# Flamingo gated cross-attention and quantised FFN on one core: half of the first FFN layer's scaled products kept in PSUM, their middle tap on ScalarE, and new orders of work

## The chip, the core and the metric

One core of a Trainium2 chip runs the whole program. Its engines are TensorE (PE), VectorE (DVE), ScalarE (ACT), GpSimd (POOL) and SyncE (SP, which here only issues DMAs). Each engine runs its own instructions in order, and semaphores tie them together. The metric is the device time of one launch in microseconds (us), lower is better.

## What is computed

There are 32 independent batch items of 256 tokens and 512 channels. Cut to what matters:

```python
x = x + tanh(g_xattn) * xattn(ctx, layernorm(x))      # 8 heads of 64, keys and values from ctx and x
x = x + tanh(g_ffn) * ffn(layernorm(x))

def ffn(x, w1, conv_w, conv_b, w2):
    h = bit_linear(x, w1)                             # 512 -> 2048; x rounded to 8 bit by token, w to -1, 0, 1
    h = depthwise_conv1d(h, conv_w, conv_b)           # 3 taps along the tokens, by channel, zero at both ends
    h = silu(h)
    return bit_linear(h, w2)                          # 2048 -> 512
```

The change lies in the product and the convolution between the two linear layers.

## The kernel before

The program is a software pipeline over the batch items. Each engine has a function `iteration(t, par)`, which is unrolled for t = 0 to 36 and calls the steps of several items at once: `live(t, 3)` stands ahead of a step of item t - 3. The order of the calls in each `iteration` is written out in the file; it was found by a search outside of it and is the only thing that sets the order on an engine. One turn of all five functions is one batch item, called a period below.

The attention of an item: the context and the normalised x are transposed into banks (`ctxT`, `xT`), scaled by ACT into `zT` and split into a high and a low half of 16 bit, `kvT_h` by ACT and `kvT_l` by POOL (`kv_lo`). PE makes `k`, `q` and `v` (three matmuls for each product of split numbers). Each comes out of its bank as a high half by ACT (`k_hi_`, `q_hi_`, `v_hi_`) and a low half by DVE (L1111). The attention goes in 8 units (4 pairs of heads by 2 tiles of 128 queries). For a unit `sim` fills the one pair of score banks, `scores_max` takes the negative maximum on DVE (L1084), `exp` on ACT (L782) empties the banks. The probabilities are split too, the high half by ACT, the low half by DVE for units 0, 2, 3, 5, 7 (`probs_lo`, L1099) and by POOL for 1, 4, 6 (`probs_lo_pool`, L1417, after `probs_split` on ACT, L806). SP issues the transposing DMAs of both halves, `pv` multiplies by v, `out_hi` and `out_lo` (L1105) split the output, `wo` projects it, and `residual` (L1128) adds x.

The FFN of an item: DVE finds the scale of each token (`first_scale`), ACT rounds (L873), DVE casts to bf16 (`first_cast`, L1148), SP issues a transposing DMA, and PE makes `f1(b, j)` for j = 0 to 7: 8 matmuls (L633) that fill one bank with two channel tiles c = 2j and 2j + 1 of 128 channels by 256 tokens. Then, for each unit j:

- `product(b, j)` on DVE (L1163) multiplies the bank by the token scales `dq1` and writes `u` in SBUF, a ring of four places with a zero column at both ends. The bank is free after it.
- `middle_tap(b, j)` on POOL (L1387) writes y = u * w1 + bias, one instruction for each channel tile.
- `taps(b, j)` on DVE (L1169, L1173) adds the left and the right tap into y, four instructions.

ACT makes silu of four tiles at a time (`silu`, L860), DVE takes the maxima (`channel_max`, L1182), a transpose on PE and `second_scale` give the scales, POOL multiplies (`hidden_scaled`, L1404, four of 128x1024 an item), DVE rounds to bf16 (`second_quant`, L1154), PE makes `f2` (L642), and `result` (L1200) adds it to the residual, which SP stores.

PSUM has eight banks: two hold the scores, one the attention's output, and five (`gen`) go round by the table `USES`. A use takes the next of the five banks, and its entry names the semaphore and the count by which its last reader is done; the step that uses the same bank next waits for that. `y` and `u` are parts of one large tile, `late`, so all three convolution steps appear as `late<-late` or `late<-gen` in rows.

Of the kernel before, what the change touches and what calls it, by code (L numbers as in the profile page):

```python
# [29 lines left out]
P = 128  # L30
# [3 lines left out]
TT = S // P  # L34
# [20 lines left out]
def build(nc, x, ctx_in, g_xattn, g_ffn, Wq, Wkv, Wout, gm, bm, gl, bl, w1, conv_w, conv_b, w2, out):  # L55
    with ExitStack() as stack:
# [91 lines left out]
        class sig:  # L148
# [87 lines left out]
            tap1_done = sem("tap1_done")  # L236
            tap0_done = sem("tap0_done")
# [27 lines left out]
        def due(count):  # L265
# [6 lines left out]
            ("d1", 0, 4, sig.dq1_ready, 1, 1), ("k", 2, 2, sig.k_lo, DT, 3), ("f1", 0, 4, sig.u_ready, FCH, 1),  # L272
            ("f1", 1, 4, sig.u_ready, FCH, 2), ("f1", 2, 4, sig.u_ready, FCH, 3), ("f1", 3, 4, sig.u_ready, FCH, 4),
            ("f1", 4, 4, sig.u_ready, FCH, 5), ("ctxT", 0, 1, sig.zT_ready, 8, 2), ("ctxT", 1, 1, sig.zT_ready, 8, 4),
            ("v", 2, 2, sig.v_lo, KT, 3), ("f1", 5, 4, sig.u_ready, FCH, 6), ("k", 3, 2, sig.k_lo, DT, 4),
            ("f2", 0, 5, sig.out_ready, TT, 1), ("q", 1, 2, sig.q_lo, 2, 2), ("f1", 6, 4, sig.u_ready, FCH, 7),
            ("v", 3, 2, sig.v_lo, KT, 4), ("f1", 7, 4, sig.u_ready, FCH, 8), ("f2", 1, 5, sig.out_ready, TT, 2),
            ("xT", 0, 1, sig.zT_ready, 8, 6), ("xT", 1, 1, sig.zT_ready, 8, 8), ("wo", 0, 3, sig.x1_ready, TT, 1),
            ("wo", 1, 3, sig.x1_ready, TT, 2), ("v", 0, 1, sig.v_lo, KT, 1), ("v", 1, 1, sig.v_lo, KT, 2),
            ("k", 0, 1, sig.k_lo, DT, 1), ("amax", 0, 4, sig.am2_ready, 1, 1), ("q", 0, 1, sig.q_lo, 2, 1),  # L280
            ("s2", 0, 4, sig.sc2_ready, 1, 1), ("k", 1, 1, sig.k_lo, DT, 2), ("pad", 29, None, None, 0, 0),
# [38 lines left out]
        DU, PU = (0, 2, 3, 5, 7), (1, 4, 6)  # L320

# [18 lines left out]
        def _(sp):  # L340
# [74 lines left out]
            def iteration(t, par):  # L415
# [6 lines left out]
                if live(t, 4):  # L422
                    quant_transpose(t - 4)
                if live(t, 3):
                    transpose_hi(t - 3, 5)
                    transpose_lo(t - 3, 5)
                    transpose_hi(t - 3, 6)
                    transpose_lo(t - 3, 6)
                    load_residual(t - 3)
                if live(t, 0):  # L430
                    load_ctx(t)
                if live(t, 3):
                    transpose_hi(t - 3, 7)
# [31 lines left out]
        def _(pe):  # L465
# [1016 lines left out]
```

## Time and profile before

| | us |
|---|---|
| median of 3 runs (2260.94 to 2267.36) | 2265.16 |
| profiled execution, its own time | 2272.29 |
| span of its instructions | 2270.5 |
| PE busy | 2036.0 |
| DVE busy | 2100.9 |
| ACT busy | 1647.2 |
| POOL busy | 1193.1 |
| mean granted clock of TensorE, share of full speed | 0.956 |

The page sums each engine's busy time over the span. Its list of groups gives, for each line and form, the count, the busy time, the mean of one instruction in ns and the idle time ahead of it with what ended it. The timeline lists instructions of one engine by start; rows of the same kind are merged, with their time together. Instructions on one engine overlap in the records by about 0.08 us at their ends. A stall that an engine suffers inside an instruction shows as a longer instruction, not as idle time.

### The profile page before, as it was taken

The numbers are of one execution on the slowest core, as the hardware profiler recorded it, in microseconds if no ns is written. First come the engines' busy times: TensorE is split into PE (matmuls) and PEld (weight loads), VectorE is DVE, ScalarE is ACT, GpSimd is POOL, SyncE is SP. The second block draws the span as 40 slices with busy tenths as digits, with TensorE's granted clock in tenths as the row PEclk, the third lists the DMA queues.
The fourth block names the chain that finished last, engine by engine and source line by source line (L and its number), as shares of the span: only waits on it lengthen the run. The fifth ranks groups of instructions, "written<-read, shape, count | busy, mean of one in ns | idle before, by whom it ended". The sixth has DMA issues, their size and how long they took to land.

```text
span 2270.5 us, 42544 instructions
## 1 busy us (share of the span) xinstructions
PE 2036.0 (90%) x13896; PEld 1134.8 (50%) x13896; DVE 2100.9 (93%) x3603; ACT 1647.2 (73%) x3242; POOL 1193.1 (53%) x1256
## 2 busy tenths in 40 slices
PE   0889899999999999989999999998999999999755
PEld 0455455555555555555555555554555555555432
DVE  2688999999999999999999999999999999999986
ACT  2858687877777877767777877777787777787530
POOL 1324565555565545556565555564555556554354
PEclk9999999999999999999999999999999999999877
DMA  6436454455455535445554554455445545553420
GB/s 214 111 69 118 84 111 97 92 108 103 97 104 107 112 73 108 102 85 117 108 108 90 102 108 99 93 112 101 96 93 108 103 94 108 107 100 67 86 56 19
DMA packets 621752, 225.13 MB, mean 99 GB/s; under 512 B 584672, under 2 KB 584672, under 8 KB 621024
## 3 DMA queue, kind: packets, MB, share of 16 engines
q1 hardware_dynamic: 618928, 214.04, 46.7%
q10 hardware_dynamic: 2608, 8.39, 1.0%
q8 instruction: 114, 1.87, 0.3%
q14 instruction: 102, 0.84, 0.1%
HBM read 62.96 MB, written 16.78 MB: 35 GB/s over the span
## 4 chain that ended last, share of the span: by engine, by line
PE 61%; DVE 18%; issue 11%; ACT 6%; DMA 1%; SPq 1%; POOL 0%; DVEq 0%; POOLq 0%; ACTq 0%
PE gen L470 12%; PE gen L471 12%; PE gen L472 12%; PE gen L642 9%; PE pv_ps L535 5%; PE sim_ps L519 5%; PE gen L633 4%; DVE p_split L1099 4%; DVE late L1154 2%; DVE late L1163 2%; DVE k_l L1111 2%; ACT probs L782 2%; ACT xq L873 1%; ACT k_h L841 1%; PE gen L547 1%
## 5 line engine op out<-in xcount | busy, mean ns | idle before, releaser
L782 ACT ACTIVATE probs<-sim_ps,nmax 128x512 f32<-128x512 f32 x512 | 347.5, 685 | 194.5 <-DVE nmax L1084 127.0
L1387 POOL TENSOR_SCALAR late<-late,cw,cb 128x256 f32<-128x256 f32 x512 | 341.4, 678 | 205.7 <-issue 194.4
L1410 POOL TENSOR_TENSOR kvT_l<-zT,kvT_h 128x512 f16<-128x512 f32 x128 | 156.2, 1232 | 447.5 <-ACT kvT_h L835 447.5
L1404 POOL TENSOR_TENSOR late<-late,sc 128x1024 f32<-128x1024 f32 x128 | 334.0, 2631 | 71.2 <-ACT sc L866 71.2
L1084 DVE TENSOR_REDUCE nmax<-sim_ps 128x2 f32<-128x1024 f32 x256 | 311.1, 1215 | 44.1 <-PE sim_ps L519 42.4
L1099 DVE SCALAR_TENSOR_TENSOR p_split<-probs,rinv,p_split 128x512 f16<-128x512 f32 x320 | 307.3, 1002 | 2.2 <-ACT p_split L794 1.9
L1417 POOL TENSOR_TENSOR p_split<-probs,p_split 128x1024 f16<-128x1024 f32 x96 | 220.7, 2299 | 164.7 <-ACT p_split L806 164.3
L794 ACT ACTIVATE p_split<-probs,rinv 128x512 f16<-128x512 f32 x320 | 212.7, 714 | 103.6 <-DVE rinv L1091 103.4
L633 PE MATMUL gen<-xqT,wT 128*128 128x256 bf16 x2048 | 255.0, 276 | 24.1 <-DVE k_l L1111 16.2
L470 PE MATMUL gen<-wkv_h,kvT_h 128*128 128x512 f16 x512 | 214.3, 419 | 64.3 <-DVE late L1163 64.3
L642 PE MATMUL gen<-wT,late 128*128 128x512 bf16 x1024 | 253.2, 387 | 15.3 <-DVE late L1154 7.7
L633 PEld LDWEIGHTS gen<-xqT,wT 128*128 128x128 bf16 x2048 | 192.6, 99 | 95.4 <-issue 57.4
L1173 DVE SCALAR_TENSOR_TENSOR late<-late,cw 128x256 f32<-128x256 f32 x512 | 230.0, 491 | 0.0
L1169 DVE SCALAR_TENSOR_TENSOR late<-late,cw 128x256 f32<-128x256 f32 x512 | 228.7, 488 | 0.0
L470 PE MATMUL gen<-kvT_h,wkv_h 128*128 128x512 f16 x512 | 198.4, 387 | 19.6 <-DVE v_l L1111 18.2
L471 PE MATMUL gen<-wkv_l,kvT_h 128*128 128x512 f16 x512 | 213.7, 417 | 0.0
L472 PE MATMUL gen<-wkv_h,kvT_l 128*128 128x512 f16 x512 | 209.6, 409 | 0.0
L535 PE MATMUL pv_ps<-pT,v_h 128*64 128x256 f16 x2048 | 194.9, 278 | 5.2 <-DMA pT<-p_split 3.7
L471 PE MATMUL gen<-kvT_l,wkv_h 128*128 128x512 f16 x512 | 197.5, 386 | 0.0
L472 PE MATMUL gen<-kvT_h,wkv_l 128*128 128x512 f16 x512 | 197.4, 386 | 0.0
L1163 DVE TENSOR_TENSOR late<-gen,dq 128x512 f32<-128x512 f32 x256 | 173.3, 678 | 6.9 <-PE gen L633 6.7
L860 ACT ACTIVATE late<-late 128x1024 f32<-128x1024 f32 x128 | 148.3, 1159 | 40.7 <-DVE late L1173 34.5
(131 smaller groups left out, 4601.0 us busy)
## 6 DMA issues: line engine op xcount, KB each, us to landing
cin<-in_ctx SPq DMA_DIRECT2D x32, 512.0 KB, 5.0
xin<-in_x SPq DMA_DIRECT2D x32, 512.0 KB, 3.9
late<-in_x SPq DMA_DIRECT2D x32, 512.0 KB, 4.0
out<-late SPq DMA_DIRECT2D x64, 256.0 KB, 2.2
pT<-p_split SPq DMA_TRANSPOSE x512, 3.3
late<-in_L_ffn_w ACTq DMA_DIRECT2D x1, 4096.0 KB, 18.1
wT<-in_L_xattn_Wkv SPq DMA_DIRECT2D x1, 2048.0 KB, 16.5
late<-in_L_ffn_w ACTq DMA_DIRECT2D x1, 2048.0 KB, 10.0
```

Of the source, the lines that this page charges most:

```text
L470: nc.tensor.matmul(ps, lh, rh, start=(i == 0), stop=False)
L471: nc.tensor.matmul(ps, lh, rl, start=False, stop=False)
L472: mm = nc.tensor.matmul(ps, ll, rh, start=False, stop=(i == n - 1))
L535: mm = nc.tensor.matmul(pv_ps[DH * h:DH * h + DH, 0:S], vv[:, k, kt, c:c + DH], pT[:, pair % 2, hl, KT * h + kt, :], start=(kt == 0 and i ...
L633: mm = nc.tensor.matmul(bank("f1", j)[:, i * S:(i + 1) * S], w1T[:, d, c], xqT[:, d, :], start=(d == 0), stop=(d == DT - 1))
L642: mm = nc.tensor.matmul(bank("f2", j), hq[:, c // 2, j * P:(j + 1) * P, c % 2], w2T[:, c, :], start=(c == 0), stop=(c == CT - 1))
L782: nc.scalar.activation(probs[:, s % 2, h, :], sim_ps[:, s % SIMS, h, :], ACT.Exp, bias=nmax[:, s % 2, h:h + 1], scale=1.0, accum_out=psums ...
L1084: nc.vector.tensor_reduce(nmax[:, s % 2, :], sim_ps[:, s % SIMS, :, :], AX.X, ALU.max, negate=True).then_inc(sig.max_ready, 1)
L1099: lo = nc.vector.scalar_tensor_tensor(p_split[:, s % 2, 1, part], probs[:, s % 2, h, :], rinv[:, s % 2, h:h + 1], p_split[:, s % 2, 0, par ...
L1173: nc.vector.scalar_tensor_tensor(y[:, c, :], u[:, j % 4, c % 2, 2:S + 2], cw[:, c, 2:3], y[:, c, :], ALU.mult, ALU.add) \
L1387: nc.gpsimd.tensor_scalar(y[:, c, :], u[:, j % 4, c % 2, 1:S + 1], cw[:, c, 1:2], cb[:, c:c + 1], ALU.mult, ALU.add) \
L1404: nc.gpsimd.tensor_tensor(silus(i), silus(i), rows(), ALU.mult) \
```

## The change

Units j = 0, 2, 4, 6 of the first layer take a new way, units 1, 3, 5, 7 keep the old one. For the new way DVE multiplies the bank by the token scales in place (`product_in_bank`), ACT reads the bank and writes y = bank * w1 + bias (`centre_tap`, two instructions), and DVE adds the outer taps with the bank as their source (`taps_from_bank`). A bank has no zero columns, so these cover 255 tokens each. The bank is held until the last of these taps: its entry in `USES` waits for `conv_ready`, where it waited for `u_ready`. The numbers of instructions on DVE stay as they were; 8 an item go from POOL to ACT.

All five orders and the table `USES` are new. The items' labels moved by one in several places (`f1(t - 4)` is now `f1(t - 3)` on PE), as the cut between two turns lies elsewhere; the order of an item's steps among themselves is what counts.

```diff
             tap1_done = sem("tap1_done")
+            centre_done = sem("centre_done")
...
-            ("d1", 0, 4, sig.dq1_ready, 1, 1), ("k", 2, 2, sig.k_lo, DT, 3), ("f1", 0, 4, sig.u_ready, FCH, 1),
+            ("f1", 0, 3, sig.conv_ready, CT, 2), ("v", 2, 1, sig.v_lo, KT, 3), ("f1", 1, 3, sig.u_ready, FCH, 2),
...
+        AJ, PJ = (0, 2, 4, 6), (1, 3, 5, 7)
...
+            def centre_tap(b, j):
+                if due(4 * (b - 1) + min((j + 1) // 2, 3) + 1):
+                    act.wait_ge(sig.hq_ready, 4 * (b - 1) + min((j + 1) // 2, 3) + 1)
+                act.wait_ge(sig.u_ready, FCH * b + j + 1)
+                for c in (2 * j, 2 * j + 1):
+                    nc.scalar.activation(y[:, c, :], bank("f1", j)[:, c % 2 * S:(c % 2 + 1) * S], ACT.Identity,
+                                         bias=cb[:, c:c + 1], scale=cw[:, c, 1:2]).then_inc(sig.centre_done, 1)
...
+            def dq_rows():
+                return dq1[:, :].rearrange("p (o n) -> p o n", o=1).broadcast_to([P, 2, S])
...
             def taps(b, j):
-                dve.wait_ge(sig.tap1_done, CT * b + 2 * j + 2)
+                dve.wait_ge(sig.tap1_done, 2 * (len(PJ) * b + PJ.index(j) + 1))
...
+            def product_in_bank(b, j):
+
+                dve.wait_ge(sig.f1_psum, FCH * b + j + 1)
+                dve.wait_ge(sig.dq1_ready, b + 1)
+                ps = bank("f1", j).rearrange("p (c n) -> p c n", c=2)
+                nc.vector.tensor_tensor(ps, ps, dq_rows(), ALU.mult).then_inc(sig.u_ready, 1)
+
+            def taps_from_bank(b, j):
+                ps = bank("f1", j).rearrange("p (c n) -> p c n", c=2)
+                dve.wait_ge(sig.centre_done, 2 * (len(AJ) * b + AJ.index(j) + 1))
+                for c in (2 * j, 2 * j + 1):
+                    nc.vector.scalar_tensor_tensor(y[:, c, 1:S], ps[:, c % 2, 0:S - 1], cw[:, c, 0:1], y[:, c, 1:S], ALU.mult, ALU.add) \
+                        .then_inc(sig.tap0_done, 1)
+                for c in (2 * j, 2 * j + 1):
+                    dve.wait_ge(sig.tap0_done, CT * b + c + 1)
+                    nc.vector.scalar_tensor_tensor(y[:, c, 0:S - 1], ps[:, c % 2, 1:S], cw[:, c, 2:3], y[:, c, 0:S - 1], ALU.mult, ALU.add) \
+                        .then_inc(sig.conv_ready, 1)
...
                 if live(t, 2):
+                    transpose_hi(t - 2, 0)
                     transpose_lo(t - 2, 0)
                 if live(t, 5):
                     store(t - 5, 0, 1 - par)
+                    store(t - 5, 1, 1 - par)
                 if live(t, 2):
                     transpose_hi(t - 2, 1)
-                if live(t, 5):
-                    store(t - 5, 1, 1 - par)
-                if live(t, 0):
-                    load_x(t)
```

Three places of the new orders follow, from the middle of the program. On PE, before: the five first f1 units of an item (`x40`, 8 matmuls each) stand in one row, between a key projection (L470 to L472) and a score unit (L519).

```order
L470 MATMUL gen<-kvT_h,wkv_h 128x512
L471 MATMUL gen<-kvT_l,wkv_h 128x512
L472 MATMUL gen<-kvT_h,wkv_l 128x512
L633 MATMUL gen<-xqT,wT 128x256 x40
L519 MATMUL sim_ps<-k_h,q_h 128x512 x2
L519 MATMUL sim_ps<-k_l,q_h 128x512 x2
```

PE now: f1(2) and f1(3) of an item (L635), with a projection ahead of them, score unit 1 between them and the output's `pv` (L537) behind.

```order
L472 MATMUL gen<-kvT_h,wkv_h 128x512
L473 MATMUL gen<-kvT_l,wkv_h 128x512
L474 MATMUL gen<-kvT_h,wkv_l 128x512
L635 MATMUL gen<-xqT,wT 128x256 x8
L521 MATMUL sim_ps<-k_h,q_h 128x512 x2
L521 MATMUL sim_ps<-k_l,q_h 128x512 x2
L521 MATMUL sim_ps<-k_h,q_l 128x512 x2
L635 MATMUL gen<-xqT,wT 128x256 x8
L537 MATMUL pv_ps<-pT,v_h 64x256 x2
```

What moved: the run of five units is broken up, with matmuls of other steps between each two of units 0 to 3.

On DVE, before: the low halves of unit 5 (L1099), the first products (L1163), and two roundings (L1154) between them.

```order
L1099 SCALAR_TENSOR_TENSOR p_split<-probs,rinv,p_split 128x512 x2
L1163 TENSOR_TENSOR late<-gen,dq1 128x2x256
L1111 SCALAR_TENSOR_TENSOR k_l<-gen,k_h 128x512
L1163 TENSOR_TENSOR late<-gen,dq1 128x2x256
L1154 TENSOR_SCALAR late<-late 128x1024 x2
L1105 SCALAR_TENSOR_TENSOR oT_l<-pv_ps,oT_h 128x256
L1163 TENSOR_TENSOR late<-gen,dq1 128x2x256
```

DVE now, from the same low halves (L1125) on: roundings are L1180, the product in place L1210, the old product L1192, and the taps from the bank L1216 and L1220.

```order
L1125 SCALAR_TENSOR_TENSOR p_split<-probs,rinv,p_split 128x512 x2
L1180 TENSOR_SCALAR late<-late 128x1024
L1137 SCALAR_TENSOR_TENSOR q_l<-gen,q_h 128x512
L1210 TENSOR_TENSOR gen<-gen,dq 128x512
L1180 TENSOR_SCALAR late<-late 128x1024
L1110 TENSOR_REDUCE nmax<-sim_ps 128x2
L1192 TENSOR_TENSOR late<-gen,dq 128x2x256
L1131 SCALAR_TENSOR_TENSOR oT_l<-pv_ps,oT_h 128x256
L1216 SCALAR_TENSOR_TENSOR late<-gen,cw,late 128x255 x2
L1220 SCALAR_TENSOR_TENSOR late<-gen,cw,late 128x255 x2
```

What moved: roundings stand apart, and the taps of unit 0 follow its product after four instructions, where all of units 0 to 3 had their products first.

On POOL, before: three scalings of the hidden units (L1404), the low half of unit 6 (L1417), the middle tap of unit 0 (L1387), the fourth scaling.

```order
L1404 TENSOR_TENSOR late<-late,sc 128x2x2x256 x3
L1417 TENSOR_TENSOR p_split<-probs,p_split 128x1024
L1387 TENSOR_SCALAR late<-late,cw,cb 128x256 x2
L1404 TENSOR_TENSOR late<-late,sc 128x2x2x256
L1374 TENSOR_SCALAR xve<-xmv 128x2
```

POOL now: the same steps are L1450, L1463 and L1433, and the low half ahead of the first scalings is that of unit 4.

```order
L1463 TENSOR_TENSOR p_split<-probs,p_split 128x1024
L1450 TENSOR_TENSOR late<-late,sc 128x2x2x256 x2
L1463 TENSOR_TENSOR p_split<-probs,p_split 128x1024
L1450 TENSOR_TENSOR late<-late,sc 128x2x2x256 x2
L1433 TENSOR_SCALAR late<-late,cw,cb 128x256 x2
L1420 TENSOR_SCALAR xve<-xmv 128x2
```

What moved: the low half of unit 6 stands in the middle of the four scalings, and the middle tap behind them, now of unit 1.

## Rows read from the trace of the kernel before

**Rows 1.** The page: busy time by engine, and the chain's shares.

```profile
PE 2036.0 (90%) x13896; PEld 1134.8 (50%) x13896; DVE 2100.9 (93%) x3603; ACT 1647.2 (73%) x3242; POOL 1193.1 (53%) x1256
...
PE 61%; DVE 18%; issue 11%; ACT 6%; DMA 1%; SPq 1%; POOL 0%; DVEq 0%; POOLq 0%; ACTq 0%
```

**Rows 2.** Windows between casts of xq: us, busy PE, PEld, DVE, ACT, POOL.

```profile
639.90:704.80 64.90, 62.06 (x432) 34.75 (x431) 62.93 (x114) 50.73 (x103) 36.95 (x40) 0.97 0.53 102
...
1169.00:1233.90 64.90, 62.06 (x432) 34.75 (x431) 62.94 (x114) 50.76 (x103) 36.96 (x40) 0.97 0.50 103
...
769.60:840.80 71.20, 63.50 (x433) 35.07 (x432) 68.37 (x114) 51.74 (x103) 42.01 (x42) 0.96 0.46 93
```

**Rows 3.** Waits of DVE and PE from 1104.2 to 1169: us, times, longest.

```profile
DVE nmax L1084 <- PE sim_ps L519: 1.0, 1, 1.0
DVE am L1187 <- PE gen L605: 0.3, 1, 0.3
...
PE gen L470 <- DVE late L1163: 2.2, 1, 2.2
PE gen L633 <- DVE k_l L1111: 0.7, 1, 0.7
```

**Rows 4.** Timeline of DVE: start, us of the row together, instruction, count.

```profile
1002.06 1.40 DVE L1099 SCALAR_TENSOR_TENSOR p_split<-probs,rinv,p_split 128x512 f16<-128x512 f32 x2
...
1042.09 0.71 DVE L1154 TENSOR_SCALAR late<-late 128x1024 bf16<-128x1024 f32 x1
...
1056.06 1.04 DVE L1169 SCALAR_TENSOR_TENSOR late<-late,cw 128x256 f32<-128x256 f32 x2
...
1109.31 3.63 DVE L1099 SCALAR_TENSOR_TENSOR p_split<-probs,rinv,p_split 128x512 f16<-128x512 f32 x2
...
1114.66 3.54 DVE L1154 TENSOR_SCALAR late<-late 128x1024 bf16<-128x1024 f32 x2
```

**Rows 5.** Timeline of POOL, the same stretch.

```profile
1110.24 2.15 POOL L1417 TENSOR_TENSOR p_split<-probs,p_split 128x1024 f16<-128x1024 f32 x1 [0.38 <-ACT p_split L806]
```

**Rows 6.** Timeline of PE, behind its wait of 2.18 us.

```profile
1119.66 0.63 PE L471 MATMUL gen<-wkv_l,kvT_h 128*128 128x512 f16 x1
1120.09 0.63 PE L472 MATMUL gen<-wkv_h,kvT_l 128*128 128x512 f16 x1
...
1122.58 0.38 PE L472 MATMUL gen<-wkv_h,kvT_l 128*128 128x512 f16 x1
```

**Rows 7.** Groups by line and form: count, busy us, mean ns, idle before.

```profile
L1084 DVE TENSOR_REDUCE nmax<-sim_ps 128x2 f32<-128x1024 f32 x256 | 311.1, 1215 | 44.1 <-PE sim_ps L519 42.4
...
L1169 DVE SCALAR_TENSOR_TENSOR late<-late,cw 128x256 f32<-128x256 f32 x512 | 228.7, 488 | 0.0
L1163 DVE TENSOR_TENSOR late<-gen,dq 128x512 f32<-128x512 f32 x256 | 173.3, 678 | 6.9 <-PE gen L633 6.7
...
L1200 DVE SCALAR_TENSOR_TENSOR late<-gen,d,late 128x512 f32<-128x512 f32 x64 | 47.4, 740 | 6.9 <-PE gen L642 6.9
...
L824 ACT ACTIVATE zT<-gen,affine 128x256 f32<-128x256 f32 x256 | 129.4, 566 | 19.4 <-PE gen L547 19.3
...
L879 ACT ACTIVATE dq<-gen 128x256 f32<-128x256 f32 x32 | 11.9, 371 | 1.6 <-PE gen L611 1.6
...
L1387 POOL TENSOR_SCALAR late<-late,cw,cb 128x256 f32<-128x256 f32 x512 | 341.4, 678 | 205.7 <-issue 194.4 <-DVE late L1163 9.8 <-DVE late L1154 1.6
L1404 POOL TENSOR_TENSOR late<-late,sc 128x1024 f32<-128x1024 f32 x128 | 334.0, 2631 | 71.2 <-ACT sc L866 71.2
```

**Rows 8.** The chain in order of time: start, us, what.

```profile
1125.04 0.76 PE sim_ps L519 x6
1125.79 0.98 PE gen L633 x8
1126.77 0.22 PE gen L470
```

**Rows 9.** The cast of xq: min/median/max ns, first and last start.

```profile
L1148 DVE CAST xq<-xq x32: 399/584/1489, 187.1 to 2208.4; 128x1024 bf16<-128x1024 int16 x32
```

More of the change, by code:

```diff
@@ new lines, in iteration @@
+                if live(t, 4):
+                    probs_hi(t - 4, 7)
+                if live(t, 3):
+                    k_hi_(t - 3, 3)
+                    probs_hi(t - 3, 0)
+                if at(t, 4):
+                    tanh_of_gates()
+                if live(t, 3):
+                    exp(t - 3, 1)
+                if live(t, 4):
+                    out_hi(t - 4, 2)
+                if live(t, 2):
+                    x_norm(t - 2)
+                if live(t, 3):
+                    v_hi_(t - 3, 3, 1 - par)
+                    sums_scale(t - 3, 1)
@@ new lines, in iteration @@
+                if live(t, 5):
+                    centre_tap(t - 5, 2)
+                if live(t, 2):
+                    kv_hi(t - 2, 1)
+                if at(t, 2):
+                    load_w1a()
+                if live(t, 3):
+                    exp(t - 3, 2)
+                    q_hi_(t - 3, 1)
+                    probs_split(t - 3, 1)
+                if live(t, 2):
+                    kv_affine(t - 2, 2)
+                if live(t, 5):
+                    centre_tap(t - 5, 4)
+                if live(t, 4):
+                    out_hi(t - 4, 3)
@@ new lines, in iteration @@
+                if live(t, 2):
+                    kv_affine(t - 2, 3)
+                    kv_hi(t - 2, 2)
+                if live(t, 3):
+                    sums_scale(t - 3, 2)
+                if live(t, 2):
+                    kv_hi(t - 2, 3)
+                if at(t, 2):
+                    magnitudes(0)
+                if live(t, 3):
+                    exp(t - 3, 3)
+                if live(t, 5):
+                    centre_tap(t - 5, 6)
+                if live(t, 3):
+                    probs_hi(t - 3, 2)
@@ new lines, in iteration @@
+                if live(t, 5):
+                    silu(t - 5, 0)
+                if live(t, 3):
+                    sums_scale(t - 3, 3)
+                if live(t, 2):
+                    v_hi_(t - 2, 0, par)
+                if live(t, 5):
+                    silu(t - 5, 1)
+                    silu(t - 5, 2)
+                    silu(t - 5, 3)
+                if live(t, 3):
+                    exp(t - 3, 4)
+                    probs_hi(t - 3, 3)
+                    sums_scale(t - 3, 4)
@@ L1220, in iteration @@
+                if at(t, 2):
+                    mean_unit(0)
+                if at(t, 3):
+                    take_magic(2)
+                if live(t, 4):
+                    taps(t - 4, 1)
+                    product(t - 4, 3)
                 if live(t, 3):
[L1221 to L1222 removed]
+                    out_lo(t - 3, 2)
                 if live(t, 2):
[L1224 to L1226 removed]
```

612 lines of the change are left out of this document (276 added, 336 removed).

## The prediction

> **What bounds the kernel now.** I read the shares of the engines and of the chain that ended last [rows 1], then the steady part in stretches [rows 2], who waits for whom in one of them [rows 3], the order of time of DVE, POOL and PE there [rows 4 to 6], and last the prices of the forms [rows 7]. The reader is to see that no single engine is the bound. DVE is busy 93% and PE 90% of the span, and 61% of the chain is PE, 18% DVE [rows 1]. A batch item takes 64.85 us: from one cast of xq to the next it is 64.9 us or a little less, with DVE busy 62.9, PE 62.0, ACT 50.7 and POOL 36.9 [rows 2].
>
> DVE's 64.85 us fall into three parts. Real waits are 1.3 us: 1.0 for PE's scores, 0.3 for the transposed channel maxima [rows 3]. Second come stalls inside instructions. A pair of low halves of the probabilities (L1099) takes 1.40 us at 1002.06 but 3.63 us at 1109.31, where POOL starts a subtraction of 2.15 us at 1110.24. A rounding (L1154) takes 0.71 us at 1042.09, but two take 3.54 us at 1114.66, beside a multiplication of POOL (L1404, 2.63 us) [rows 4, 5, 7]. These two cost 2.2 and 2.1 us. Smaller ones beside POOL's middle taps, such as a pair of taps of 1.04 us at 1056.06 where two of 0.48 are the rule [rows 4, 7], add an estimated 0.8 us. Together DVE stands still behind POOL for 5.1 us a period. The rest, 64.85 - 1.3 - 5.1 = 58.4 us, is its own work with its gaps.
>
> PE's 64.85 us hold two waits: 2.2 us ahead of a v projection whose bank a product on DVE has yet to empty, and 0.7 us ahead of an f1 unit [rows 3]. After the first the matmuls start 0.43 us apart (1119.66, 1120.09), while they are 0.22 us apart in the chain at 1126.77 [rows 6, 8]: TensorE went on at 1.2 GHz of its two levels, 1.2 and 2.4 GHz, after it had stood idle for 2.2 us. Until 1122.58 [rows 6] eight matmuls are dearer by 0.21 us each, 1.7 us in all. PE's own work is then 64.85 - 2.9 - 1.7 = 60.3 us. The two engines hold each other: DVE is held by POOL just where PE issues five f1 units in a row and needs DVE's products to free the banks for what follows.
>
> **The change, part by part.** *Middle taps 0, 2, 4, 6 go from POOL to ACT.* POOL loses 8 instructions of 678 ns (L1387), 5.4 us an item [rows 7]; it was not the bound, but each is a reader of SBUF beside DVE. ACT gains 8 of 128x256 out of PSUM with scale and bias from SBUF. The nearest row is L824, the same form, 566 ns; without the two vectors L879 takes 371 ns [rows 7]. That bounds the eight by 3.0 and 4.5 us, and I take 4.5, as the form is the same. ACT rises from 50.7 to 55.2 us. It runs in order, so an exponential may stand behind a tap; the cover is its idle time, 14 us of 64.85 before, about 7 after.
>
> *Products in place and taps out of the bank.* The trace has no DVE instruction that writes PSUM. The same multiplication to SBUF takes 678 ns (L1163), and DVE's instructions on 512 elements that read a bank lie between this and 740 ns (L1200) [rows 7]. I take no difference; the bounds for the four of an item are -0.3 and +0.3 us. The 16 bank taps read y and the weight from SBUF, the product from PSUM. The nearest rows are L1200 (PSUM, SBUF, a vector: 740 ns for 512) and the undisturbed L1099 (two from SBUF, a vector: 1.40 us for two) [rows 4, 7]. They agree within 0.05 us, so I take nothing here either; with the 62 ns between L1163 and L1200 as the error either way the bounds are -1.0 and +1.0 us for 16.
>
> These rows show no dearer PSUM side. The Trainium skill (VectorE: DVE Perf Modes, the section on the TRN2 errata) has a rule that speaks against the change: a VectorE instruction out of PSUM pays some 62 cycles more than one out of SBUF. By that, an estimate from the page, 16 taps would cost 1.0 us an item and the sum below would shrink by some 29 us. L1200 beside L1099 speaks against it.
>
> *What the taps free.* In the trace, what POOL holds up has two sides in SBUF (L1099, the taps) or is a rounding from SBUF to SBUF (L1154). L1163 and L1200, which read a bank, have means of 678 and 740 ns over all their runs [rows 7]. So half the taps can now lie beside POOL's long subtractions at no cost. The Trainium skill (SBUF — State Buffer, Who interferes with whom) states this division: one SBUF input is free, two are shared with GpSimd's reads, and the second to come is blocked outright. The trace agrees, with 3.63 against 1.40 us.
>
> *The new order.* On PE f1 units no longer stand five in a row. Between f1(0) and f1(3) lie two projections (12 matmuls of 0.22 us each), two score units of 0.76 and two f1 units of 0.98 us [rows 8]: 5.2 + 1.5 + 2.0 = 8.7 us. In it DVE has two products, a maximum of 1.2 us, an output half (no longer than a product) and the four taps of unit 0, 0.68 x 3 + 1.2 + 4 x 0.48 = 5.2 us [rows 7], and ACT two centre taps. The bank of unit 0 is now held until its last tap, not only to its product, and f1(3) waits for that. I walked once round the new orders with the durations of the rows, with PE's transposes of the maxima as zero. One projection and one score unit later, at 3.4 us, come the second scales; POOL multiplies two parts (4.2 to 9.4 us), waits for ACT's split of unit 6, subtracts from 11.3 to 13.5, and multiplies the others until 18.8. DVE's low halves of unit 5 (from 9.5) and its first rounding (10.9) fall into POOL's idle time; its second rounding (12.7) meets the subtraction and stands 0.8 to 2.2 us. The subtractions on the kv tiles near 28 and 38 us meet bank taps and maxima. I take 2.9 us of stalls for 5.1, and 1.2 us of waits for 1.3: 58.4 + 2.9 + 1.2 = **62.5 us** a period. PE's 60.3 us then leave 2.2 us of waits, in smaller pieces, mostly without the fall of the clock. The cover is thin at two places: the bank of unit 0 comes free about 1 us ahead of f1(3), that of unit 4 about 1.3 us ahead of f1(7).
>
> SP's order moves too: both stores stand together ahead of the high half of unit 1, the load of x behind unit 3. What they wait for comes some microseconds before it is needed in the walk, so they count nothing. The casts of xq run from 187.1 to 2208.4 us [rows 9], and of their 31 intervals 28 count as steady: 28 x (64.85 - 62.5) = 66 us. Four periods are 5 to 7 us longer, the one from 769.6 takes 71.2 us with DVE busy for 68.4 [rows 2], 23 us in all: a shift of DVE against POOL adds stalls there. The result now stands about 1 us further ahead of the residual that reuses its buffer, which makes such shifts rarer; I count half, 11 us. Weight setup, fill and drain I count at nothing, with 15 us either way. Sum: 2272.3 - 66 - 11 = 2195 us against the profiled run. The median of before lies 7.1 us under that run, so the forecast is **2188 us**; with the bounds of the forms (1.3 us a period), of the stalls and of the fill it is 2145 to 2240.
>
> **The rivals.** *The stalls only move.* A stall shifts everything behind it; if DVE meets POOL's long instructions as often as before, 5.1 us, the period stays near 64.8 and the time at 2265 us. For it: the stalls hang on shifts of a microsecond, as the long periods show. Against it: half the taps can't stall now. Chance 0.12. *ACT becomes late: the slower side.* The centre tap of unit 0 stands ahead of exp(0) on ACT, and the bank, the taps and f1(3) hang on it. It decides once ACT's queue runs more than 1 us behind my walk. Then PE waits at f1(3) or f1(7); a wait like that of before costs 2.2 us and 1.7 us for the clock [rows 3, 6]. At one place the period is 62.5 + 3.9 = 66.4 us, and 28 x 1.55 = 43 us more make 2308 us; at both it is some 2400. For it: ACT goes from 78% to 88% of a period. Against it: in the walk ACT is in time. Chance 0.22. *PE alone is left.* If DVE meets next to no stall the period is PE's 60.3 us and 0.3 more: 2265 - 28 x 4.25 - 22 = 2124 us. Chance 0.06, since two engines filled that far rarely fit.
>
> **How the numbers follow.** The forecast has 0.60, the moved stalls 0.12, the late ACT 0.22, PE alone 0.06. The range of 2140 to 2285 us holds the forecast, the unchanged case and the mild end of the late ACT; outside are PE alone and most of the late ACT, under 0.2 with the forecast's edges. A measurement of this kernel can tell 0.3%, 7 us, from no change. Faster by more: 0.60 + 0.06 + 0.01 = 0.67; within: 0.11; slower: 0.22.
>
> **What would show it.** Steady stretches of 62 to 63 us; POOL near 31.5 and ACT near 55 us in each; bank taps (L1216, L1220) near 480 ns, products in place (L1210) near 680, centre taps (L868) near 566; fewer L1125 and L1180 above 2 us; PE's wait of 2.2 us gone. Wrong would be: bank taps near 550 ns, PE waiting at f1 for a tap (L1220), exponentials late behind L868, or as many long L1125 and L1180 as before.

## The result, and the profile after

| | before | after |
|---|---|---|
| median of the runs, us | 2263.18 (2260.94 to 2267.36, 4 runs) | 2111.05 (2109.36 to 2112.94, 4 runs) |
| ratio, 95% interval | | 0.9312 (0.9288 to 0.9336) |
| profiled execution, its own time, us | 2272.3 | 2111.5 |
| mean granted clock of TensorE | 0.956 | 0.982 |

The change saves 6.9%. That is faster than the forecast of 2188 us and outside the range, which ended at 2140.

The page of after, busy time by engine (compare [rows 1]):

```profile
PE 1976.9 (94%) x13834; PEld 1116.6 (53%) x13896; DVE 1967.1 (93%) x3603; ACT 1757.1 (83%) x3498; POOL 972.2 (46%) x1000
```

DVE has the same 3603 instructions and 134 us less busy time: what went is standing still, not work. Most of it stood on two lines of before:

```profile
L1099 DVE SCALAR_TENSOR_TENSOR p_split<-probs,rinv,p_split 128x512 f16<-128x512 f32 x320 | 307.3, 1002 | 2.2 <-ACT p_split L794 1.9 <-issue 0.3
...
L1154 DVE TENSOR_SCALAR late<-late 128x1024 bf16<-128x1024 f32 x128 | 162.9, 1293 | 3.6 <-POOL late L1404 3.6
```

With their means of now, 740 and 1012 ns (L1125 and L1180 below), the low halves give (1002 - 740) x 320 = 84 us and the roundings (1293 - 1012) x 128 = 36 us. The taps had 488 and 491 ns where they have 474 or less now, and give the small rest. So the stalls that went were not on taps; experiment 4 shows what the bank is needed for.

Windows between casts of xq, as in [rows 2], columns as there:

```profile
974.40:1035.20 60.80, 60.45 (x429) 34.16 (x430) 59.43 (x113) 54.26 (x109) 30.06 (x31) 1.00 0.55 110
1035.20:1095.90 60.70, 60.40 (x428) 34.17 (x430) 59.41 (x112) 54.27 (x109) 29.76 (x31) 1.00 0.55 109
1399.90:1460.60 60.70, 60.38 (x429) 34.18 (x430) 59.33 (x112) 54.31 (x109) 30.07 (x31) 1.00 0.57 108
```

A period takes 60.7 us where it took 64.9. PE is busy for 60.4 of them, at a granted clock of 1.00 (2.4 GHz), and DVE for 59.4. The longest waits of PE and DVE in the second window, against [rows 3], in us, times, longest ("issue" is a wait for nothing that the profile shows):

```profile
DVE late L1154 <- issue: 0.5, 1, 0.5
PE gen L613 <- DVE k_l L1137: 0.2, 1, 0.2
DVE nmax L1110 <- PE sim_ps L521: 0.2, 1, 0.2
```

PE's waits of 2.2 and 0.7 us are gone. So is the spell at 1.2 GHz behind the first of them.

The groups by line and form, DVE, then ACT and POOL (count, busy us, mean ns, idle before), for [rows 7]:

```profile
L1125 DVE SCALAR_TENSOR_TENSOR p_split<-probs,rinv,p_split 128x512 f16<-128x512 f32 x320 | 224.2, 740 | 5.4 <-ACT p_split L801 5.1 <-issue 0.3
L1180 DVE TENSOR_SCALAR late<-late 128x1024 bf16<-128x1024 f32 x128 | 129.3, 1012 | 6.6 <-POOL late L1450 6.6
L1202 DVE SCALAR_TENSOR_TENSOR late<-late,cw 128x256 f32<-128x256 f32 x256 | 111.4, 474 | 0.0
...
L1220 DVE SCALAR_TENSOR_TENSOR late<-gen,cw,late 128x255 f32<-128x255 f32 x256 | 110.2, 471 | 0.0
L1216 DVE SCALAR_TENSOR_TENSOR late<-gen,cw,late 128x255 f32<-128x255 f32 x256 | 109.3, 467 | 0.7 <-ACT late L868 0.7
L1210 DVE TENSOR_TENSOR gen<-gen,dq 128x512 f32<-128x512 f32 x128 | 87.5, 684 | 0.1
...
L868 ACT ACTIVATE late<-gen,cb,cw 128x256 f32<-128x256 f32 x256 | 132.0, 578 | 27.7 <-DVE gen L1210 27.7
...
L1433 POOL TENSOR_SCALAR late<-late,cw,cb 128x256 f32<-128x256 f32 x256 | 155.1, 614 | 231.9 <-issue 216.7
```

The prices of the new instructions are those of the nearest rows: bank taps 467 and 471 ns beside 474 for a tap from SBUF, the product in place 684 for 678, the centre tap 578 for 566. That the stalls went can be read from the timeline of DVE in the same window:

```profile
1044.36 1.46 DVE L1180 TENSOR_SCALAR late<-late 128x1024 bf16<-128x1024 f32 x1
...
1048.70 0.86 DVE L1220 SCALAR_TENSOR_TENSOR late<-gen,cw,late 128x255 f32<-128x255 f32 x2
...
1050.14 0.86 DVE L1180 TENSOR_SCALAR late<-late 128x1024 bf16<-128x1024 f32 x1
...
1060.29 0.84 DVE L1216 SCALAR_TENSOR_TENSOR late<-gen,cw,late 128x255 f32<-128x255 f32 x2
...
1068.80 0.87 DVE L1220 SCALAR_TENSOR_TENSOR late<-gen,cw,late 128x255 f32<-128x255 f32 x2
...
1092.54 1.08 DVE L1165 TENSOR_SCALAR un<-am 128x2 f32<-128x2 f32 x1
```

and of POOL beside it:

```profile
1043.13 2.14 POOL L1463 TENSOR_TENSOR p_split<-probs,p_split 128x1024 f16<-128x1024 f32 x1 [2.67 <-DMA pT<-p_split]
1045.22 5.24 POOL L1450 TENSOR_TENSOR late<-late,sc 128x1024 f32<-128x1024 f32 x2
...
1060.10 2.27 POOL L1456 TENSOR_TENSOR kvT_l<-zT,kvT_h 128x512 f16<-128x512 f32 x2
...
1068.90 2.27 POOL L1456 TENSOR_TENSOR kvT_l<-zT,kvT_h 128x512 f16<-128x512 f32 x2 [0.48 <-ACT kvT_h L842]
...
1091.46 2.13 POOL L1463 TENSOR_TENSOR p_split<-probs,p_split 128x1024 f16<-128x1024 f32 x1 [5.26 <-ACT p_split L813]
```

In this window bank taps lie beside the second two scalings of POOL (from 1045.22) and beside both pairs of kv subtractions, at 0.84 to 0.87 us a pair, which is their undisturbed price. Three stalls are left: the rounding of 1.46 us (0.8 above the 0.7 of [rows 4]), the next of 0.86 (0.2), and L1165, whose shortest run takes 0.17, with 1.08 (0.9): 1.9 us a period where there were 5.1.

**Where 160.8 us went** (2272.3 - 2111.5). The cast of xq now runs

```profile
L1174 DVE CAST xq<-xq x32: 415/417/429, 186.1 to 2050.0; 128x1024 bf16<-128x1024 int16 x32
```

where it ran from 187.1 to 2208.4 [rows 9]: 157.4 us less. Of the 31 intervals the first 28 give 28 x (64.85 - 60.7) = 116 us as steady periods. Another 16 us come from three long ones of 71.1, 70.2 and 71.5 that have no counterpart now: 18 us above 64.85, less 2 for uneven intervals of either run (mainly 64.2 and 63.3 before; 58.5, 61.7 and 61.0 after). The last three fall from 70.1 + 68.4 + 51.0 to 60.7 + 56.9 + 46.4: 25.5 us. The head gives 1.0, the drain 2.4.

### The profile page after: what moved, and what is told of

Read it like the earlier page. It is cut to its first block and busy times, and to the rows that moved or that the text cites. A ratio compares the mean times of both kernels' runs of the same rounds, so it can differ in the third digit from the quotient of the medians.

```text
span 2109.7 us, 42478 instructions
## 1 busy us (share of the span) xinstructions
PE 1976.9 (94%) x13834; PEld 1116.6 (53%) x13896; DVE 1967.1 (93%) x3603; ACT 1757.1 (83%) x3498; POOL 972.2 (46%) x1000
## 3 DMA queue, kind: packets, MB, share of 16 engines
q8 instruction: 114, 1.87, 0.4%
## 5 line engine op out<-in xcount | busy, mean ns | idle before, releaser
L1463 POOL TENSOR_TENSOR p_split<-probs,p_split 128x1024 f16<-128x1024 f32 x96 | 212.8, 2217 | 357.7 <-ACT p_split L813 319.9
L1450 POOL TENSOR_TENSOR late<-late,sc 128x1024 f32<-128x1024 f32 x128 | 321.1, 2530 | 101.2 <-ACT sc L881 101.2
L635 PE MATMUL gen<-xqT,wT 128*128 128x256 bf16 x2048 | 264.7, 276 | 12.8 <-DVE late L1220 8.4
L1433 POOL TENSOR_SCALAR late<-late,cw,cb 128x256 f32<-128x256 f32 x256 | 155.1, 614 | 231.9 <-issue 216.7
L644 PE MATMUL gen<-wT,late 128*128 128x512 bf16 x962 | 243.0, 385 | 11.3 <-DVE late L1180 7.7
L635 PEld LDWEIGHTS gen<-xqT,wT 128*128 128x128 bf16 x2048 | 191.9, 99 | 94.9 <-issue 54.6
L1125 DVE SCALAR_TENSOR_TENSOR p_split<-probs,rinv,p_split 128x512 f16<-128x512 f32 x320 | 224.2, 740 | 5.4 <-ACT p_split L801 5.1
L472 PE MATMUL gen<-wkv_h,kvT_h 128*128 128x512 f16 x512 | 195.9, 383 | 2.3 <-DVE wT L1080 2.3
L472 PE MATMUL gen<-kvT_h,wkv_h 128*128 128x512 f16 x512 | 195.0, 381 | 0.8 <-ACT zT L831 0.7
L473 PE MATMUL gen<-wkv_l,kvT_h 128*128 128x512 f16 x512 | 195.3, 381 | 0.0
L474 PE MATMUL gen<-wkv_h,kvT_l 128*128 128x512 f16 x512 | 195.3, 381 | 0.0
L537 PE MATMUL pv_ps<-pT,v_h 128*64 128x256 f16 x2048 | 194.2, 277 | 0.6 <-DMA pT<-p_split 0.6
L644 PEld LDWEIGHTS gen<-wT,late 128*128 128x128 bf16 x1024 | 98.3, 99 | 112.1 <-issue 17.9
L868 ACT ACTIVATE late<-gen,cb,cw 128x256 f32<-128x256 f32 x256 | 132.0, 578 | 27.7 <-DVE gen L1210 27.7
## 6 DMA issues: line engine op xcount, KB each, us to landing
late<-in_L_ffn_w ACTq DMA_DIRECT2D x1, 2048.0 KB, 10.6
```

The source lines that it names most:

```text
L472: nc.tensor.matmul(ps, lh, rh, start=(i == 0), stop=False)
L473: nc.tensor.matmul(ps, lh, rl, start=False, stop=False)
L474: mm = nc.tensor.matmul(ps, ll, rh, start=False, stop=(i == n - 1))
L537: mm = nc.tensor.matmul(pv_ps[DH * h:DH * h + DH, 0:S], vv[:, k, kt, c:c + DH], pT[:, pair % 2, hl, KT * h + kt, :], start=(kt == 0 and i ...
L635: mm = nc.tensor.matmul(bank("f1", j)[:, i * S:(i + 1) * S], w1T[:, d, c], xqT[:, d, :], start=(d == 0), stop=(d == DT - 1))
L644: mm = nc.tensor.matmul(bank("f2", j), hq[:, c // 2, j * P:(j + 1) * P, c % 2], w2T[:, c, :], start=(c == 0), stop=(c == CT - 1))
```

## The experiments

Each has its median in us and the ratio to before with its 95% interval. Theory A: DVE's stalls behind POOL made the period of before, and the new orders together with the bank as the source of half the taps removed them. Rival B: the new orders alone did it (no five f1 units in a row). Rival C: the load moved from POOL to ACT did it. Then come experiments on what bounds the kernel now, and on the long periods.

**1. Before, with POOL's long instructions short.** Most stalls go, orders and way stay.

```diff
+                n = S if b < 2 else S // 8
-                nc.gpsimd.tensor_tensor(silus(i), silus(i), rows(), ALU.mult) \
+                nc.gpsimd.tensor_tensor(silus(i)[:, :, :, 0:n], silus(i)[:, :, :, 0:n], rows()[:, :, :, 0:n], ALU.mult) \
...
+                n = 4 * S if b < 2 else S // 2
-                nc.gpsimd.tensor_tensor(p_split[:, s % 2, 1, :], ...
+                nc.gpsimd.tensor_tensor(p_split[:, s % 2, 1, 0:n], ...
```

> The kernel before, but from the third item on POOL's scalings of the hidden units cover an eighth of their tokens and its low halves of the probabilities an eighth of their elements (the rest of these values is left as it is); orders and waits are those of before. If DVE's stalls behind POOL's long instructions are what made the period 64.85 us, DVE has 58.4 + 1.3 us left, PE's 60.3 us become the bound, and the time is about 2125 us. If it was the run of five f1 units and its banks, the period stays over 64 us and the time over 2240 us.

Measured: 2088.32, 0.9223 (0.9173 to 0.9274), lower than either expected. A window:

```profile
1200.00:1260.10 60.10, 60.10 (x434) 34.47 (x432) 58.60 (x112) 50.46 (x102) 24.55 (x40) 1.00 0.59 111
```

PE is filled, and the clock stays at 1.00. DVE's busy time falls from 62.9 to 58.6 us. In before's steady period neither PE nor DVE waits for POOL's results [rows 3], so what the cut frees is the time in which DVE stood. With five f1 units in a row the old order reaches 60.1 us once DVE hardly stands still. What follows: the stalls were worth up to 175 us (8.5 of them lie behind the last cast, where POOL's scalings stand on the path), and PE's 2.9 us of waits and its 1.7 us at 1.2 GHz were their consequence. That run of units cost nothing by itself.

**2. After, with the same cut.**

> The changed kernel with the same cut of POOL's instructions. If PE is the bound there (busy 60.4 of 60.74 us), it stays within 0.5% of 2111 us although DVE loses 1.9 us of stalls. If the stalls still count, it gains up to 1.9 us a period, to about 2058 us.

Measured: 2080.92, 0.919 (0.9149 to 0.9231), 1.4% under after, where at most 0.5% was expected with PE as the bound. Its steady periods are 60.3 us, 0.4 less; 28 of them are 11 of the 30 us. The first interval (56.8 for 58.5), the last three (60.1 + 56.2 + 42.4 for 60.7 + 56.9 + 46.4) give another 7, and 10.6 lie behind the last cast (49.1 us for 59.7), where POOL's scalings stand on the path (experiment 11). The 1.9 us of stalls that are left cost 0.4 a period.

**3. The new orders with the old way for all units.** Products go to `u`, all taps read it, all middle taps are on POOL, those of units 0, 2, 4, 6 beside their neighbours'.

```diff
-            ("f1", 0, 3, sig.conv_ready, CT, 2),
+            ("f1", 0, 3, sig.u_ready, FCH, 1),
...
-                nc.vector.tensor_tensor(ps, ps, dq_rows(), ALU.mult).then_inc(sig.u_ready, 1)
+                product(b, j)
...
             def taps_from_bank(b, j):
...
+                taps(b, j)
...
+                    middle_tap(t - 3, 0)
```

> The new orders with the old way for all units: every product goes to u in SBUF, all middle taps run on POOL (0 and 2 placed behind the subtraction of unit 6 and ahead of tap 3, 4 and 6 ahead of 5 and 7), banks are free after the product. If the order alone makes the gain, the time is within 1% of 2111 us. If the taps' freedom from POOL makes it, stalls come back: DVE has 58.4 us of its own, 1.3 of waits and 3 to 5 of stalls, 62.7 to 64.7 us a period, 2170 to 2230 us.

Measured: 2374.03, 1.0481 (1.0421 to 1.0542), slower than before, so both expectations missed it. The taps of this kernel, by line:

```profile
L1190 DVE SCALAR_TENSOR_TENSOR late<-late,cw 128x256 f32<-128x256 f32 x512 | 382.8, 786 | 2.2 <-POOL late L1414 1.9
L1194 DVE SCALAR_TENSOR_TENSOR late<-late,cw 128x256 f32<-128x256 f32 x512 | 320.3, 664 | 0.0
```

Against 474 ns that is (312 + 190) x 512 = 257 us of stalls, 8 a period. The orders put the taps of the even units just where POOL is busy. Rival B falls; with another placement of the four middle taps this kernel might be better, which wasn't tried.

**4. The new orders, middle taps on ACT, but all taps from SBUF.** The difference to after is where 4 products an item go, and so the source of 16 taps (and of ACT's middle taps); banks are free after the product, earlier than in after.

```diff
-                    nc.scalar.activation(y[:, c, :], bank("f1", j)[:, c % 2 * S:(c % 2 + 1) * S], ACT.Identity,
+                    nc.scalar.activation(y[:, c, :], u[:, j % 4, c % 2, 1:S + 1], ACT.Identity,
...
-                nc.vector.tensor_tensor(ps, ps, dq_rows(), ALU.mult).then_inc(sig.u_ready, 1)
+                product(b, j)
...
-                    nc.vector.scalar_tensor_tensor(y[:, c, 1:S], ps[:, c % 2, 0:S - 1], cw[:, c, 0:1], ...
+                    nc.vector.scalar_tensor_tensor(y[:, c, :], u[:, j % 4, c % 2, 0:S], cw[:, c, 0:1], ...
```

> The new orders with the even middle taps on ScalarE, but the products go to u in SBUF, and ScalarE and the outer taps read u; banks are free after the product. If it is only POOL's relief and the order that count, it is within 0.5% of 2111 us. If the bank as a source keeps taps out of POOL's way, a period is 1 to 3 us longer, 2140 to 2200 us.

Measured: 2330.19, 1.0293 (1.0246 to 1.034), 219 us above after and far over the 2140 to 2200 expected. Its groups on DVE, where L1212 is the even units' first tap, L1125 the low halves and L1180 the roundings:

```profile
L1212 DVE SCALAR_TENSOR_TENSOR late<-late,cw 128x256 f32<-128x256 f32 x256 | 249.9, 1016 | 0.2 <-ACT late L868 0.2
L1125 DVE SCALAR_TENSOR_TENSOR p_split<-probs,rinv,p_split 128x512 f16<-128x512 f32 x320 | 224.1, 740 | 5.5 <-ACT p_split L801 5.2 <-issue 0.3
...
L1180 DVE TENSOR_SCALAR late<-late 128x1024 bf16<-128x1024 f32 x128 | 120.3, 942 | 6.6 <-POOL late L1446 6.6
```

So the new orders free the low halves (740 ns for 1002) and much of what the roundings lost (942 for 1293), bank taps or not; in experiment 3 the same two have 754 and 932 ns. In exchange they lay taps beside POOL. The four lines of taps have 1016, 613, 684 and 472 ns here, and (542 + 139 + 210 - 2) x 256 = 228 us is 7.1 us a period, where this kernel's period of 68.1 us is 7.4 longer than after's. Its timeline of DVE, where L1212 and L1216 are the even units' taps:

```profile
1031.24 2.55 DVE L1212 SCALAR_TENSOR_TENSOR late<-late,cw 128x256 f32<-128x256 f32 x2
...
1035.89 2.74 DVE L1202 SCALAR_TENSOR_TENSOR late<-late,cw 128x256 f32<-128x256 f32 x2
...
1084.28 3.02 DVE L1212 SCALAR_TENSOR_TENSOR late<-late,cw 128x256 f32<-128x256 f32 x2
```

and of POOL:

```profile
1031.05 2.46 POOL L1452 TENSOR_TENSOR kvT_l<-zT,kvT_h 128x512 f16<-128x512 f32 x2
1035.60 2.36 POOL L1459 TENSOR_TENSOR p_split<-probs,p_split 128x1024 f16<-128x1024 f32 x1 [2.09 <-ACT p_split L813]
...
1081.55 5.47 POOL L1446 TENSOR_TENSOR late<-late,sc 128x1024 f32<-128x1024 f32 x2
```

The first pair begins 0.2 us into POOL's pair and ends 0.3 us behind it, at 1033.79. The third begins within the second scaling and ends at 1087.30, where POOL is done at 1087.02. At the same places the bank taps of after take 0.84 to 0.87. The Trainium skill (SBUF — State Buffer, Who interferes with whom) has it that a VectorE instruction which needs the port shared with GpSimd is blocked outright while the other holds it; the trace agrees, with 3.02 us against 0.87. Rival C gives 44 us in these orders (2374 to 2330, experiment 3 and this one), and leaves the kernel slower than before. Taps moved to ACT in the orders of before, with `u` as the source, were not tried.

**5. The same with POOL short.** As experiment 4, with the cuts of experiment 1 and POOL's kv low halves cut to an eighth of the tokens.

> The kernel whose even middle taps run on ScalarE out of SBUF (2330 us, 68.1 us a period), with POOL's scalings, low halves of the probabilities and low halves of the kv tiles cut to an eighth from the third item on. If all of its loss against the changed kernel is DVE's stalls on taps with two sides in SBUF, it comes back to 60.3 to 61 us a period, 2080 to 2110 us. If the ring u or ScalarE's reads of SBUF cost, it stays above 62 us, over 2150 us.

Measured: 2086.51, 0.919 (0.9167 to 0.9213), as expected, and 6 us above experiment 2. So nearly all that experiment 4 loses is lost behind POOL; `u` and the SBUF source by themselves cost little.

**6. The new way in the old orders**, for units 0 and 7 only, whose taps stand nearest to their products there.

```diff
-            ("f1", 0, 4, sig.u_ready, FCH, 1)
+            ("f1", 0, 4, sig.conv_ready, CT, 2)
...
-            ("f1", 7, 4, sig.u_ready, FCH, 8)
+            ("f1", 7, 4, sig.conv_ready, CT, 16)
...
+        AJ, PJ = (0, 7), (1, 2, 3, 4, 5, 6)
...
+                    centre_tap(t - 4, 0)
...
-                    middle_tap(t - 4, 0)
```

> The orders of before, with the new way for units 0 and 7 alone (those whose banks its order allows to be held): product in place, centre tap on ScalarE, outer taps from the bank. The two large stalls of before are on low halves and roundings, not on taps, so if the new way pays only in an order that lays it beside POOL's long instructions, this stays within 1% of 2265 us. If the way pays by itself, half of the units' gain shows, 2190 to 2220 us.

Measured: 2640.94, 1.1645 (1.1589 to 1.1702); both missed it. PE's waits in the whole run:

```profile
PE gen L550 <- DVE late L1196: 147.4, 29, 6.1
PE gen L473 <- DVE late L1196: 114.8, 31, 4.8
PE gen L473 <- DVE v_l L1126: 110.9, 29, 3.8
```

L1196 is the last bank tap. The old order needs the two banks earlier than these taps release them: PE waits 147.4 / 29 = 5.1 and 114.8 / 31 = 3.7 us an item for them. Together with experiments 3 and 4: neither the orders alone nor the way for two units in the old orders helps; the new orders lay each unit's taps soon behind its product and beside POOL's long instructions, which only bank taps bear without a loss.

**7. What bounds after: one PE step less.** The last slice of `k` (12 matmuls an item, about 2.6 us) is left out.

```diff
-                split(bank("k", j), [(...) for d in range(DT)]) \
+                split(bank("k", j), [(...) for d in range(DT if b < 2 else DT - 1)]) \
```

> The changed kernel with the last of the four slices of the model dimension left out of every k projection from the third item on: 12 matmuls of 0.216 us, 2.6 us of PE's work an item. If PE is the bound of the changed kernel, the period falls until DVE (59.4 busy and 0.6 of gaps) is next, from 60.74 to about 60.1 us, 15 to 25 us in all: 2086 to 2096. If something else bounds it, nothing changes.

Measured: 2130.83, 0.9394 (0.9339 to 0.9449), 20 us *above* after, with less work: both missed it. Three windows in a row:

```profile
1043.50:1105.50 62.00, 59.76 (x416) 33.94 (x418) 59.66 (x112) 53.87 (x109) 29.85 (x31) 0.97 0.53 107
1105.50:1167.40 61.90, 59.39 (x417) 33.74 (x418) 59.86 (x113) 54.21 (x110) 29.85 (x31) 0.98 0.54 108
1167.40:1228.00 60.60, 58.04 (x416) 32.98 (x418) 59.86 (x112) 54.01 (x110) 29.51 (x31) 1.00 0.56 109
```

PE's longest wait in the first of them:

```profile
PE gen L613 <- DVE s L1241: 1.6, 1, 1.6
```

PE, now ahead of DVE, stands 1.6 us at the transpose of the second scales, in all three periods. In two of three the clock falls to 1.2 GHz behind that wait, and the period takes 1.3 to 1.4 us more; in the third it doesn't (1.00), and the period is 60.6 us, with DVE busy for 59.9.

**8. The same with POOL short.** The cuts of experiments 7 and 1 together.

> Both cuts, PE's 2.6 us and POOL's long instructions. With POOL's cut alone PE bounds at 60.33 us (2080.9). If that is right, the period now falls to DVE's 57.7 us busy and 0.6 of gaps, 58.3 to 59 us, about 2030 us. If the period were set by a loop of waits and not by PE's load, it stays near 2080.

Measured: 2050.77, 0.9044 (0.8999 to 0.9088); 2030 was expected. Periods are 59.2 us, with PE busy for 58.0 and DVE for 57.6. Only both together let the period fall by 1.5 us.

**9. One PE step more** (a slice of `k` summed twice) and **an extra maximum on DVE** of 2.2 us an item.

```diff
+                ds = list(range(DT)) + ([DT - 1] if b >= 2 else [])
...
+                if half == 0 and b >= 2:
+                    nc.vector.tensor_reduce(spare[:, :], z[:, 0:8, r, :].rearrange("p j n c -> p c j n"), AX.XY, ALU.max)
```

> The changed kernel with one slice more in every k projection from the third item on: 12 matmuls more, 2.6 us of PE's work an item. If PE has no slack in the changed kernel, the period grows by 2.3 to 2.6 us, to 63.1 to 63.3, and the time to about 2180 us. If PE only waits its turn in a loop with DVE, the growth is under half of that.

Measured: 2173.38, 0.9578 (0.956 to 0.9596), near the 2180 expected, with periods of 62.9 us and PE busy for 62.8: the period grows by 2.2 us, PE's step of 2.6 less its slack of 0.3.

> The changed kernel with the first maximum over channels done once more into a spare place: 2.2 us of DVE's work an item, no new stall, one sixtieth of the period. DVE has 60.0 of 60.74 us filled (59.4 busy, 0.6 of gaps), so by its load the period becomes 62.2 us and the time about 2152 us. If PE alone were the bound and DVE's place loose, it stays within 0.7 us of slack, under 2130 us; if the shift lays DVE against POOL's instructions, it is over 2170 us.

Measured: 2213.51, 0.9756 (0.9737 to 0.9774), 61 us above the 2152 expected from load. PE's largest wait over the whole run:

```profile
PE gen L614 <- DVE s L1244: 45.0, 31, 1.7
```

and one window:

```profile
1000.00:1064.60 64.60, 62.22 (x433) 35.07 (x433) 61.69 (x113) 54.27 (x110) 30.05 (x31) 0.97 0.53 103
```

DVE's 2.2 us become 3.9 in most periods: the same wait as in experiment 7, with the fall of the clock behind it (0.97). The time lies where the expectation put new stalls behind POOL, but not for that reason: DVE is busy for 61.7 us, the old 59.4 and the new 2.2.

**10. The long periods of before.** The residual on DVE one step later, so that it would never wait for the store of an earlier result.

```diff
                     probs_lo(t - 2, 2)
+                if live(t, 4):
+                    channel_max(t - 4, 0)
                 if live(t, 3):
...
                     residual(t - 3, 1, 1 - par)
-                if live(t, 4):
-                    channel_max(t - 4, 0)
```

> The kernel before with the two residual steps on DVE moved behind the first maximum over channels, 2.2 us further from the result whose store they wait for. If a store that lands late is what starts the four long periods, these vanish and the time is 15 to 25 us lower, about 2245 us. If not, it stays within 0.3% of 2265 us.

Measured: 2401.98, 1.059 (1.0535 to 1.0644), the opposite of what was hoped for: nearly every period is a long one, 70 to 71 us. PE's waits from 1196.4 to 1266.4:

```profile
PE gen L470 <- DVE v_l L1111: 3.8, 1, 3.8
PE gen L470 <- DVE late L1163: 2.2, 1, 2.2
```

In before's own long period from 785 to 842 the same line waits for the same producer, and the period begins with a residual that stood for a store; in the timeline of DVE of before:

```profile
819.57 1.41 DVE L1128 SCALAR_TENSOR_TENSOR late<-gen,gx,late 128x512 f32<-128x512 f32 x2 [1.28 <-DMA out<-late]
...
834.31 1.80 DVE L1139 TENSOR_SCALAR un<-am 128x2 f32<-128x2 f32 x1
...
836.23 2.23 DVE L1144 TENSOR_SCALAR d<-un,wmean 128x2 f32<-128x2 f32 x1
```

and of POOL:

```profile
833.68 7.11 POOL L1404 TENSOR_TENSOR late<-late,sc 128x1024 f32<-128x1024 f32 x3 [2.07 <-ACT sc L866]
```

So a delay of 1.3 to 2.2 us at the residual is enough to tip the old order: steps that take 0.17 and 0.21 us elsewhere then meet POOL's three scalings, and each stands until one of them, some 2.4 us long, is over (836.1, 838.5). That the delay suffices is shown; that the store's earlier place on SP keeps after free of it is only argued.

**11. A better version: the last item's scalings on DVE.** In after's drain POOL multiplies alone, with DVE idle:

```profile
2087.22 10.35 POOL L1450 TENSOR_TENSOR late<-late,sc 128x1024 f32<-128x1024 f32 x4 [11.02 <-ACT sc L881]
```

```diff
+                if b == B - 1:
+                    dve.wait_ge(sig.sc2_ready, b + 1)
+                    nc.vector.tensor_tensor(silus(i), silus(i), rows(), ALU.mult).then_inc(sig.h_scaled, 1)
...
             def hidden_scaled(b, i):
+                if b == B - 1:
+                    return
```

> The changed kernel with the four scalings of the hidden units of the last item on DVE instead of POOL, where nothing else runs any more. POOL took 10.35 us for them at the end; a product with both sides in SBUF should take DVE about 1.1 us for 1024 elements, 4.5 us in all. 4 to 6 us less than 2111 us, 2105 to 2107; no other change.

Measured: 2104.88 (2103.73 to 2105.51), 0.9276 (0.9259 to 0.9294), 6.2 us (0.3%) under after and the fastest that computes everything. A scaling on DVE there:

```profile
2087.71 1.23 DVE L1181 TENSOR_TENSOR late<-late,sc 128x1024 f32<-128x1024 f32 x1 [1.14 <-ACT sc L881]
```

With its rounding it starts every 1.87 us, where POOL gives one in 2.6.

## Why the prediction was wrong

The direction held, and so did the mechanism of fewer stalls; their size didn't, and PE, which was to wait 2.2 us a period, is full. The time is 77 us under the forecast and near the rival *PE alone is left* (2124 us), which I had given 0.06. Its condition, next to no stall on DVE, is not what happened: 1.9 us are left, and PE is full all the same.

- **The terms that held.** Bank taps, products in place and centre taps cost what the nearest rows cost (the 471, 684 and 578 ns above). By the rule of the Trainium skill (VectorE: DVE Perf Modes, the section on the TRN2 errata), 16 taps at a dearer PSUM side would have cost an estimated 29 us. The measured 467 and 471 ns beside 474 decide against it for these taps. PE's own work of 60.3 us is 60.4 now, and was 60.1 in experiment 1. Half the taps can lie beside POOL at no cost: shown by experiments 4 and 5. ACT came to 54.3 us and wasn't late; in the steady periods its rival's signs are missing, and the whole run has 8.4 us of PE idle ahead of f1 behind L1220.
- **The step that failed:** "I take 2.9 us of stalls for 5.1, and 1.2 us of waits for 1.3". Stalls are 1.9 us, waits 0.7, and DVE's own work is 60.7 - 1.9 - 0.7 = 58.1 for 58.4. The three misses are 1.0 + 0.5 + 0.3 = 1.8 us, which is the 62.5 less the 60.7 measured. Over 28 periods that is 50 us. By the profiled runs, the forecast's 2195 against 2111.5, the miss is 83.5 us; 34 are left. For the 2.9 us the prediction names only the second rounding, at 0.8 to 2.2 us, and it stands 0.8. The kv subtractions do meet bank taps and maxima, and at no cost. The 0.9 us of L1165 beside POOL's low half were not in the walk; in before this step mostly took 0.17 us.
- **"I count half" of the long periods.** None is left. The other half of 23 us, 12, was missing.
- **"Weight setup, fill and drain I count at nothing".** The last three intervals gave 25.5 us, of which some 5 are the fourth long period (70.1), and head and drain gave 3.4. Less what the uneven intervals take back, this is the rest of 22.
- **How I read before.** "DVE is held by POOL just where PE issues five f1 units in a row" put some weight on that run. Experiment 1 keeps it and gets 60.1 us, so it had none. Had I priced PE's waits and its clock as consequences of the stalls, the rule would have been plain: take away enough stall, and the period falls to the fuller engine. My 2.2 us of PE waits at 62.5 us were an outcome of DVE's sum, and that sum was 1.8 us too high.
- **The range** left out *PE alone*, on "two engines filled that far rarely fit". They do fit here: 60.4 and 59.4 of 60.7. Experiments 2, 7 and 8 say how near both are: removing DVE's stalls alone gives 0.4 us, removing PE's work alone gives none, both together 1.5.

## What to carry to other kernels

When two engines share a period and one of them shows stalls, price every wait of the other that follows from them before summing: 4.3 us less of stalls on DVE were worth 4.8 us of period here (experiment 1), PE's waits and its clock included. An operand moved to PSUM is worth as much as the orders let it lie beside GpSimd's long instructions: the new way for two units in the old orders took 16% longer, the new orders with the old way 5% longer, and both together save 6.9%. Removing work from TensorE can cost time, if the wait that it then has is followed by a lower clock.

## What the hardware showed that I had not expected

- A DVE instruction that POOL holds up ends with POOL's, however small it is: 128x2 steps of 0.17 and 0.21 us took 1.80 and 2.23 (experiment 10). These steps and the roundings (0.7 us, 1.46 beside POOL) have one side in SBUF, not two: "one SBUF input is free" in the prediction is too wide. Maxima (1.22), products (0.68) and bank taps (0.86 a pair) beside such instructions of POOL kept their price.
- A wait of 1.6 us on TensorE was followed by 1.2 GHz in two of three periods and by 2.4 GHz in the third (experiment 7). Where it fell, the period took 1.3 to 1.4 us more, and with 2.6 us less of work an item the kernel became 20 us slower.
- A delay of 2.2 us at one step of the old order cost 5 to 6 us in nearly every period (experiment 10), as it set DVE's steps against other instructions of POOL.
